# Two Toeplitz buffers used by turns in a state-space convolution with a decoded linear layer

### Which function is being tuned?

```python
def _L0_cond_ref(u, length, ...):
    u_m = u * mask[:, None, :]
    kernel = _get_kernel(log_dt, C, log_A_real, A_imag, Lq)   # (64, 1024)
    y = irfft(rfft(u_m, n=2 * Lq) * rfft(kernel, n=2 * Lq))[..., :Lq]
    y = y + u_m * D[:, None]
    return y * mask[:, None, :]

def _L0_ffn_ref(x, qweight, lut4, lut8, bias):
    e = norm(x, axis=-1)
    w_l = dequant_kbit(qweight, lut4, 4)
    w_h = dequant_kbit(qweight, lut8, 8)
    y = where((e > 64.0)[..., None], x @ w_h.T, x @ w_l.T) + bias
...
x = x + _L0_ffn_ref(_L0_cond_ref(x, ...), ...)
x = x + _L1_ffn_ref(_L1_cond_ref(x, ...), ...)
```

### What was edited?

A second Toeplitz buffer lies in `act0`. Even quarters use the first buffer, odd ones the second. The load of a quarter's tiles waits for the convolution of the quarter two before it, is issued as one transfer a row h in place of two, and stands in the queue ahead of that quarter's codes. The one wait for the tiles stands in unit 0. `conv_done` starts at 2 in place of 1.

```diff
-        toe = r3[:, :].rearrange("p (h c) -> p h c", h=4)
+        toe = [r3[:, :].rearrange("p (h c) -> p h c", h=4), act0[:, 0:4, TC:TC + L]]
...
-            with sp.Fori(0, NQ) as q:
+            def rows_for(q):
                 sp.wait_ge(xm_done, q + 1)
...
+            def toeplitz_for(q, par):
+                sp.wait_ge(k_stored, 80)
+                sp.wait_ge(conv_done, q + 1)
+                for hh in range(4):
+                    sp.dma_start(toe[par][:, hh], toe_src[bass.ds(q, 1), :, hh]).then_inc(toe_in[par], 16)
+            def codes_for(q):
                 sp.wait_ge(lo_stored, 16)
...
                 sp.dma_start(lp, lp_src[bass.ds(q, 1)]).then_inc(lp_in, 16)
-                sp.wait_ge(k_stored, 80)
-                for part, sem_in, used in ((1, toe_hi_in, conv_hi), (0, toe_lo_in, conv_done)):
-                    sp.wait_ge(used, q + 1)
-                    for hh in range(4):
-                        sp.dma_start(toe[:, hh, 512 * part:512 * part + 512],
-                                     toe_src[bass.ds(q, 1), :, hh, 512 * part:512 * part + 512]).then_inc(sem_in, 16)
+            rows_for(0)
+            codes_for(0)
+            toeplitz_for(0, 0)
+            with sp.Fori(0, NQ // 2 - 1) as two:
+                for n in range(1, 3):
+                    rows_for(two * 2 + n)
+                    toeplitz_for(two * 2 + n, n % 2)
+                    codes_for(two * 2 + n)
+            rows_for(NQ - 1)
+            toeplitz_for(NQ - 1, 1)
+            codes_for(NQ - 1)
...
-            def quad(q, first, last):
+            def quad(q, par, load, first, last):
                 for u in range(3 * NPAIR):
                     unit(q, u, (lambda: rank(q - 1)) if u == 2 and not first else None)
                     if u == 0:
                         pe.wait_ge(px_free, q * 2 + 2)
-                        pe.wait_ge(toe_hi_in, q * 64 + 64)
-                    if u == 1:
-                        pe.wait_ge(toe_lo_in, q * 64 + 64)
+                        pe.wait_ge(toe_in[par], load * 64 + 64)
                     for bank, j in after.get(u, ()):
-                        mm = convolve(bank, j)
-                    if u == 3:
-                        mm.then_inc(conv_hi, 1)
+                        mm = convolve(bank, j, par)
...
-            with pe.Fori(1, NQ - 1) as q:
-                quad(q, False, False)
+            with pe.Fori(0, NQ // 2 - 1) as two:
+                quad(two * 2 + 1, 1, two, False, False)
+                quad(two * 2 + 2, 0, two + 1, False, False)
```

More of the change, by code:

```diff
@@ L240, in build_kernel @@
         k_stored = sem("k_stored"); lo_stored = sem("lo_stored"); parts_stored = sem("parts_stored")
-        xq_in = sem("xq_in"); toe_hi_in = sem("toe_hi_in"); toe_lo_in = sem("toe_lo_in")
-        conv_hi = sem("conv_hi"); rep_in = [sem("rep_in0"), sem("rep_in1")]; lp_in = sem("lp_in")
+        xq_in = sem("xq_in"); toe_in = [sem("toe_in0"), sem("toe_in1")]
+        rep_in = [sem("rep_in0"), sem("rep_in1")]; lp_in = sem("lp_in")
         xm_done = sem("xm_done"); lb_done = sem("lb_done"); oh_done = sem("oh_done")
@@ L332, in _ @@
                 sp.dma_start(lp, lp_src[bass.ds(q, 1)]).then_inc(lp_in, 16)
-                sp.wait_ge(k_stored, 80)
-                for part, sem_in, used in ((1, toe_hi_in, conv_hi), (0, toe_lo_in, conv_done)):
-                    sp.wait_ge(used, q + 1)
-                    for hh in range(4):
-                        sp.dma_start(toe[:, hh, 512 * part:512 * part + 512],
-                                     toe_src[bass.ds(q, 1), :, hh, 512 * part:512 * part + 512]).then_inc(sem_in, 16)
-            sp.wait_ge(conv_done, NQ + 1)
+            rows_for(0)
[9 more added lines that the diff above has]
+            codes_for(NQ - 1)
+            sp.wait_ge(conv_done, NQ + 2)
             sp.wait_ge(lb_done, 4 * NQ + 4)
@@ L757, in _ @@
         def _(pe):
-            pe.sem_inc(conv_done, 1)
-            pe.sem_inc(conv_hi, 1)
+            pe.sem_inc(conv_done, 2)
             pe.sem_inc(px_full, 2)
@@ L826, in rank, with convolve @@
                           ).then_inc(rank_full, 1)
-            def convolve(bank, j):
+            def convolve(bank, j, par):
                 lo = max(512 * bank, P * j)
@@ L832, in convolve @@
                     mm = pe.matmul(ps[32 * hh:32 * hh + 32, bank, lo - 512 * bank:512], ut[:, j, 32 * hh:32 * hh + 32],
-                                   toe[:, hh, lo - P * j:512 * bank + 512 - P * j],
+                                   toe[par][:, hh, lo - P * j:512 * bank + 512 - P * j],
                                    start=(j == 0), stop=(j == 4 * bank + 3), skip_group_check=True)
@@ L865, in _ @@
             transposes(1)
-            quad(0, True, False)
-            with pe.Fori(1, NQ - 1) as q:
-                quad(q, False, False)
-            quad(NQ - 1, False, True)
+            quad(0, 0, 0, True, False)
+            with pe.Fori(0, NQ // 2 - 1) as two:
+                quad(two * 2 + 1, 1, two, False, False)
+                quad(two * 2 + 2, 0, two + 1, False, False)
+            quad(NQ - 1, 1, NQ // 2 - 1, False, True)
             pe.wait_ge(mux_free, 12 * NQ + 3)
@@ L1261, in quad @@
                     if u == 9:
-                        ve.wait_ge(conv_done, q + 2)
+                        ve.wait_ge(conv_done, q + 3)
                         ve.wait_ge(sq_done, q + 1)
```

### Where does the old version spend its time?

How to read it: one execution, slowest core, us unless ns; L and a number is a source line. 1 busy time by engine, 2 the same in 40 slices (tenths; PEclk the granted TensorE clock), 3 DMA queues, 4 the chain that set the end, 5 groups by cost and what they waited for, 6 DMA issues and landing times.

```text
span 1315.3 us, 24808 instructions
## 1 busy us (share of the span) xinstructions
PE 1099.9 (84%) x8801; PEld 803.7 (61%) x8801; DVE 622.3 (47%) x1318; ACT 296.6 (23%) x731; POOL 295.5 (22%) x242
## 2 busy tenths in 40 slices
PE   0016888888888988877999997399999999999998
PEld 0004555555555555546888886377777777767776
DVE  6983768766776777776111223433131214221211
ACT  3292112211111111224111102223232323100000
POOL 6741543433443443420000201220101000000000
PEclk9997989988888988898999999599999999989999
DMA  6124445654444444523224322783645012052211
GB/s 114 52 83 106 133 135 166 185 148 135 131 136 142 131 141 143 152 88 97 93 100 143 114 97 99 210 198 92 163 89 168 17 49 81 8 165 84 80 64 48
DMA packets 160297, 150.62 MB, mean 115 GB/s; under 512 B 102506, under 2 KB 122346, under 8 KB 160114
## 3 DMA queue, kind: packets, MB, share of 16 engines
q1 hardware_dynamic: 144786, 115.31, 31.4%
q0 software_dynamic: 9600, 34.08, 7.9%
q10 hardware_dynamic: 5856, 0.44, 0.3%
HBM read 112.66 MB, written 37.13 MB: 114 GB/s over the span
## 4 chain that ended last, share of the span: by engine, by line
PE 62%; DMA 14%; SPq 8%; DVE 8%; issue 4%; ACT 3%; ACTq 1%; POOL 0%; DVEq 0%; POOLq 0%
PE ps L1039 14%; PE ps L949 13%; PE ps L917 11%; DMA ruv<-k_pad 9%; PE ps L832 6%; PE ps L808 6%; SPq L337 4%; DMA ruv<-x_sorted 3%; SPq L326 3%; PE ps L1049 2%; DVE act L1282 2%; PE ps L1012 2%; PE ps L886 1%; ACT w L584 1%; ACT w L591 1%
## 5 line engine op out<-in xcount | busy, mean ns | idle before, releaser
L1256 DVE COPY_PREDICATED ps<-w,ps 128x384 f32<-128x384 uint8 (+7 forms) x768 | 213.1, 325 | 137.1 <-PE ps L808 128.4
L808 PEld LDWEIGHTS ps<-ruv,act 128*128 128x128 bf16 x3072 | 197.5, 103 | 121.0 <-issue 75.2
L808 PE MATMUL ps<-ruv,act 128*128 128x136 bf16 x3072 | 226.7, 232 | 21.5 <-ACT w L607 20.8
L832 PE MATMUL ps<-ruv,w 128*32 128x512 f32 (+3 forms) x1536 | 171.0, 542 | 48.6 <-DMA ruv<-k_pad 48.4
L486 POOL TENSOR_TENSOR ruv<-w,cst 128x408 bf16<-128x408 bf16 x128 | 127.1, 1015 | 282.4 <-PE ps L808 203.0
L949 PE MATMUL ps<-hi_lo 128*128 128x512 f32 x512 | 163.3, 400 | 0.0
L917 PE MATMUL ps<-wq_hi,xs_hl 128*128 (+1 forms) x544 | 153.2, 396 | 1.7 <-DVE xs_hl L1305 1.6
L607 ACT ACTIVATE w<-ps 128x48 f32 (+3 forms) x384 | 59.5, 206 | 385.0 <-DVE ps L1256 385.0
L1039 PE MATMUL ps<-hi_lo 128*128 128x512 f32 x512 | 143.2, 396 | 0.0
L917 PEld LDWEIGHTS ps<-wq_hi,xs_hl 128*128 128x128 f32 x544 | 101.0, 189 | 22.3 <-issue 2.5
L1039 PEld LDWEIGHTS ps<-hi_lo 128*128 128x128 f32 x512 | 95.5, 189 | 29.7 <-issue 10.3
(11 more groups left out here) (212 smaller groups left out, 1117.4 us busy)
## 6 DMA issues: line engine op xcount, KB each, us to landing
ruv<-k_pad SPq DMA_DIRECT2D x128, 256.0 KB, 5.2
act<-code_lo SPq DMA_DIRECT2D x128, 128.0 KB
ruv<-x_sorted SPq DMA_DIRECT2D x17, 512.0 KB, 5.2
y_slots<-ruv SPq DMA_DIRECT2D x17, 512.0 KB, 4.6
w<-in_x SPq DMA_DIRECT2D x64, 128.0 KB, 5.4
ruv<-in_x POOLq DMA_DIRECT2D x16, 512.0 KB, 4.0
x_rows<-ruv POOLq DMA_DIRECT2D x16, 512.0 KB, 6.2
ruv<-in_L_cond_W SPq DMA_DIRECT2D x8, 512.0 KB, 4.4
```

The lines of the kernel that those rows point to most:

```text
L808: mm = pe.matmul(ps[:, 2 + 2 * j + g, at:at + A17 * 8], oh[pr % 2][:, g, k * P:k * P + P], lb[pr % 2][:, g, part].rearrange("p o a -> p (o ...
L832: mm = pe.matmul(ps[32 * hh:32 * hh + 32, bank, lo - 512 * bank:512], ut[:, j, 32 * hh:32 * hh + 32], toe[:, hh, lo - P * j:512 * bank + 5 ...
L1256: ve.copy_predicated(rows[:, :, :, 0:w], m.unsqueeze(3).broadcast_to([P, 2, 8 * (end - first), w]), rows[:, :, :, w:2 * w]).then_inc(mux[s ...
```

### What were the times without the change?

| what | value |
|---|---|
| median of three runs | 1312.58 us (1310.94 to 1318.24) |
| the profiled execution's own time | 1316.97 us |
| its span in the profile | 1315.3 us |
| granted TensorE clock, mean of the span | 0.941 |
| TensorE matmuls, busy | 1099.9 us (84%) |
| VectorE, busy | 622.3 us (47%) |
| GpSimd, busy | 295.5 us (22%) |
| chain of waits: DMA from `k_pad` | 9% of the span |
| chain of waits: issue of L337 and of L326 | 4% and 3% of the span |
| first and last start of a convolution matmul | 119.8 and 582.6 us |

### What was expected?

A loop through the transfers was taken to bound the stage's 30.40 us quarters; at 25 to 26 us each, 16 x 4.9 = 78 us saved, less about 3 at the start, gave 1238 us, range 1212 to 1275.

### Faster or slower?

Run time went down by 5.2%.

With the change the kernel takes 1245.93 us (median of four runs, 1243.2 to 1246.96) against 1314.31 us before (four runs, 1310.94 to 1318.24). The ratio is 0.9475, 95% interval 0.9442 to 0.9509: 68 us less.

The account below looks back on a forecast made before the run.

Parts of the forecast that it names:

- the loads must leave the path: Second stage: issuing a quarter's tiles during the quarter before, into the other buffer, takes roughly 11 us of issue and landing off.
- 2.5 us of wait: Each quarter of the second stage: TensorE's idle time before the convolution goes on, about 2.5 us, goes.
- near 3 us of slow matmuls: Each quarter: if no idle time as long is left, the clock stays up; TensorE's 26.25 us become 23.4.
- 25 to 26 us a quarter: Second stage, 16 quarters: expected time of a quarter after the change, against 30.40 us before.
- 78 less 3: Whole kernel: 16 x 4.9 = 78 us saved in the quarters, less about 3 us at the start.
- The start: Start of the stage: the first convolution waits for whole tiles instead of the upper half, costing about 3 us.
- the next loop: Table parts, issued behind the codes as before, bound next: GpSimd's product at 376.96 waited 4.91 us for its transfer.
- The way to the other side: Tiles ahead delay the next codes by 7.62 us; VectorE's decoding waits: 4 us lost against 2.5 gained, 1337 us; slower 0.03.

### Why was the prediction right?

The kernel went from 1314.31 to 1245.93 us; 1238 was predicted, in a range of 1212 to 1275.

**The cause.** Before the change, the Toeplitz tiles of a quarter landed too late because of their place in SyncE's queue. The loads of the upper half stood behind the second four code loads, which wait for VectorE, and behind the table parts. The loads of the lower half, the one that TensorE waited for (35.6 of 37.8 us), stood behind those of the upper: in the quarter from 355 us the first of them was issued 2.1 us after its place in the buffer had come free (376.39 against 374.30), and the last took 7.62 us to land. The change puts the tiles a quarter ahead. With only the queue's order changed and the one buffer kept (the upper half of the tiles ahead of the second four code loads) the kernel took 1247.29 us, within 1.4 us of the time with two buffers. With two buffers, one wait for whole tiles, and the tiles left last in the queue it took 1333.63 us, slower than the 1306.48 us of the kernel before in the same series. The prediction said that the loads must leave the path, which held; it took the other buffer for the means, and that was not needed. It took the tiles as one load; the quarter's first eight convolution matmuls, on the upper half, ran at 380.64 without a wait, 5 us before the last load landed, so the half that held TensorE up was the lower.

**The gain has two halves, as predicted.** The prediction counted 2.5 us of wait and near 3 us of slow matmuls in each quarter. Over fourteen quarters TensorE's idle time fell by 35.4 us and its busy time, for the same matmuls, by 35.3 us: 2.5 us each a quarter. That the second half follows from the first is shown by filling the wait with matmuls that nobody reads: the granted clock from 130 to 560 us rose from 0.91 to 0.99, the table and convolution matmuls were busy 368.6 us instead of 397.7 (367.6 with the change), and the kernel took 1285.05 us, 21 us less than before, in spite of 38.7 us of added work. Of the two clock levels, 1.2 and 2.4 GHz, the slow matmuls behind the wait ran at the lower: the granted clock from 356.9 to 362.0 us was 0.50, and eight of them took 1.94 us at 359.59 against 1.06 at 365.26. The Trainium skill, "TensorE: Matmul & The Clock Gate", section "HAM oscillation — how this bites in real kernels", describes this loop: a wait for a transfer in each pass lets the clock fall, and each pass begins slow. The trace agrees for twelve of fifteen quarters, with waits of 1.83 to 3.27 us, shorter than those of the page's example; after the other three waits (1.80, 1.86 and 2.24 us) the granted clock stayed at 1.00.

**The size.** The stage was forecast at 25 to 26 us a quarter; it measured 24.49 in the mean (342.88 / 14). Before, the mean was 29.54 (413.50 / 14) and not the 30.40 of the quarter from which the sum was taken, so the two errors nearly cancel, which is luck: 5.05 us a quarter against 4.9. From the start of the kernel to the first transposition behind the stage (598.29 before, 524.20 after) the change took off 74.1 us; the forecast was 78 less 3. These are sums of one profiled execution each. The kernel before varies more than the change's kernel does (1310.94 to 1318.24 us in one series, 1301.03 to 1320.45 in a later one with a median of 1306.48), so the 68 us of the medians are known to some 8 us.

**The start.** 3 us were charged for the first convolution's wait for whole tiles. It began 2.3 us later (122.11 against 119.80), and by the first table matmul of the second quarter 1.2 us of that was left (146.94 against 145.76), since the kernel before then waited for the lower half.

**The step that was wrong: the next loop.** The prediction said that the table parts would bound the quarter next, since GpSimd's product waits for their transfer. GpSimd does still wait, 75.6 us in 14 quarters or 5.4 each, but TensorE waited for its product only 0.5 us in all. In the quarter of 24.37 us TensorE is busy 23.02 and VectorE 20.95; the chain of waits there runs over TensorE's matmuls and, near the quarter's end, over VectorE's copies and ScalarE, behind which TensorE stands for 1.35 us. The forecast of the time did not hang on this, because 25 to 26 us were set just above the 23.4 us of TensorE work at full clock.

**What was left out.** Behind the stage the kernel takes 4.0 us longer than before (721.0 against 717.0 us from the first transposition to the end), and 74.1 less 4.0 is the 70.1 us by which the profiled spans differ. The instructions there are the same. In the profiles of the three further kernels that stretch took 717.2, 718.9 and 722.4 us, so a difference of this size needs no cause in the change; with one profile each, none is shown.

**The way to the other side** was that the codes, now behind the tiles, hold up VectorE's decoding. The decoding (62 instructions) was never idle for its transfer in the profile after.

### What carries over to other kernels?

Before adding a buffer, read in the queue's timeline when a late load is issued and when its target was free: if the load stands behind issues that wait for something else, moving it in the queue may give the whole gain. The Trainium skill, "Trainium Kernel Development and Optimization", section "Best Practices", says "Double-buffer for performance: Overlap DMA with compute"; here 1247.29 us with one buffer and the order changed, and 1333.63 with two in the old order (and one wait for whole tiles), show that the overlap is what counts, and that a second buffer doesn't bring it by itself. Where a wait of TensorE recurs in a loop, price it with the slow matmuls behind it, taken from the same rows early and late in a pass.

### What did the runs show of the hardware?

Useless work can shorten a kernel: 40 matmuls of 60 ns each in a wait, 2.40 us a quarter, made it 1.8% faster, because the granted clock stayed up. The slow work need not begin right behind the wait. In one quarter before the change the convolution went on at 565.47 after a wait of 2.23 us; the eight matmuls there took 1.06 us, and the next eight, at 568.53, took 1.94. So a search for slow rows has to look some microseconds past the wait. And not each such wait was followed by slow work: after one of 1.86 us, which ended at 151.51, eight matmuls took 1.06 us, and the granted clock from 152 to 175 us was 1.00; a wait of 1.83 us, which ended at 446.32, was followed by slow work (a granted clock of 0.94 up to the next such wait). So the length of the one wait does not sort these quarters. The work of a quarter, from the end of one such wait to the start of the next, took 24.4 to 24.6 us at a granted clock of 1.00, and 27.6 us where it was 0.88 (355.28 to 382.88).
